# A decoder kernel with five reorderings at the seams of its stages, the main one in the retention

**Profile.** The page is one execution under the profiler, slowest core; times in us unless marked ns, Lnnn a source line. Parts: engine busy times, 40 slices in busy tenths (PEclk is TensorE's granted clock), DMA queues, the critical chain, the costliest instruction groups (busy, mean ns, idle before and its releaser), DMA issues. The chain is left out here.

```text
span 2136.9 us, 28800 instructions
## 1 busy us (share of the span) xinstructions
PE 1837.0 (86%) x8960; PEld 1072.8 (50%) x8960; DVE 1602.2 (75%) x4002; ACT 1066.4 (50%) x2736; POOL 629.7 (29%) x960
## 2 busy tenths in 40 slices
PE   6999999999998799999899999898987100799997
PEld 3344454444435477777644444674543100477775
DVE  4877867867853488888654989566887798799995
ACT  2466666666673566666434877342333200344443
POOL 5123123132112022222100630342233002377774
PEclk9899999999999999999999999999998555899999
DMA  8425144154110510000000000003010001000000
GB/s 194 86 55 96 31 71 82 28 86 85 18 61 20 172 63 1 2 1 1 1 0 0 0 0 0 20 0 97 6 31 19 19 0 30 10 16 16 16 16 18
DMA packets 57182, 78.54 MB, mean 37 GB/s; under 512 B 21460, under 2 KB 46411, under 8 KB 53323
## 3 DMA queue, kind: packets, MB, share of 16 engines
q1 hardware_dynamic: 54719, 76.36, 16.6%
q10 hardware_dynamic: 2316, 0.40, 0.1%
HBM read 49.28 MB, written 27.06 MB: 36 GB/s over the span
## 5 line engine op out<-in xcount | busy, mean ns | idle before, releaser
L551 DVE TENSOR_REDUCE nm<-banks 128x1 f32<-128x512 f32 (+3 forms) x608 | 369.0, 657 | 128.1 <-PE banks L747 102.9
L493 ACT ACTIVATE PT<-banks 128x512 f32<-128x512 f32 (+3 forms) x768 | 344.8, 493 | 189.9 <-PE banks L760 174.0
L760 PE MATMUL banks<-Qs,XT 99*128 99x512 bf16 (+3 forms) x768 | 248.8, 330 | 10.5 <-ACT PT L493 10.3
L1848 PE MATMUL banks<-XT,wguT 128*128 128x512 f32 x576 | 252.4, 601 | 4.8 <-DVE XT L1682 3.1
L743 PE MATMUL banks<-XT,Qs 96*128 96x512 bf16 (+3 forms) x768 | 235.4, 338 | 19.9 <-DVE nm L551 11.2
L1293 ACT ACTIVATE Pr<-banks,nmx 128x77 f32<-128x77 f32 x512 | 159.0, 330 | 83.4 <-DVE nmx L910 80.2
L426 POOL TENSOR_SCALAR_AFFINE_SELECT PT<-PT 128x512 f32<-128x512 f32 x128 | 81.6, 637 | 374.9 <-ACT PT L493 374.9
L1848 PEld LDWEIGHTS banks<-XT,wguT 128*128 128x128 f32 x576 | 110.9, 193 | 144.2 <-issue 133.1
L775 PE MATMUL banks<-PT,V 128*32 128x512 f32 (+3 forms) x1536 | 164.5, 500 | 0.1
L760 PEld LDWEIGHTS banks<-Qs,XT 99*128 99x128 bf16 x768 | 73.4, 98 | 174.1 <-ACT PT L493 121.8
L2698 PE MATMUL banks<-wguT,h_xqT 128*128 128x352 f32 x512 | 159.3, 465 | 0.1
(11 more groups left out here) (354 smaller groups left out, 3725.1 us busy)
## 6 DMA issues: line engine op xcount, KB each, us to landing
parts_d<-part SPq DMA_DIRECT2D x96, 128.0 KB, 2.4
Qs<-parts_d SPq DMA_DIRECT2D x96, 128.0 KB, 5.2
XT<-parts_d SPq DMA_DIRECT2D x16, 384.0 KB, 9.3
vw_d<-room SPq DMA_DIRECT2D x32, 154.0 KB
VW<-vw_d SPq DMA_DIRECT2D x12, 384.0 KB
X<-in_x_dram SPq DMA_DIRECT2D x4, 1024.0 KB, 11.0
XT<-parts_d SPq DMA_DIRECT2D x16, 256.0 KB, 6.1
out_dram<-vt_xo SPq DMA_DIRECT2D x32, 128.0 KB, 1.7
```

The lines of the kernel that those rows point to most:

```text
L493: act.activation(PT[:, K % 3, h, 0:n], scores_at(G, k, h)[:, 0:n], ACT.Exp, scale=HD0 ** -0.5).then_inc(exp_done, 1)
L551: dve.tensor_reduce(out, a, AX.X, ALU.max, negate=True).then_inc(s_maxed, 1)
L760: mm = pe.matmul(o[:, 0:q1 - q0], Ks[0:ROWSM, G % NG, h, j * P:(j + 1) * P], Qs[0:ROWSM, G % NG, h, q0:q1], start=True, stop=True)
L1848: mm = pe.matmul(ps[:, m, :], env.wguT[:, c, k, m * P:(m + 1) * P], env.XT[:, c, BLK * b:BLK * b + BLK], start=c == 0, stop=c == CH - 1)
```

**Old kernel.**

- time, median of 3 runs: 2140.57 us (2138.24 to 2140.59)
- the profiled execution: 2138.67 us, span 2136.9 us, mean granted TensorE clock 0.935
- TensorE busy over the span: 1837.0 us (86%)
- VectorE busy over the span: 1602.2 us (75%)
- ScalarE busy over the span: 1066.4 us (50%)
- retention, 1450 to 1650 us: TensorE busy 171.59 of 200 us, VectorE 157.35, ScalarE 64.48
- warping, 1666 to 1812 us: VectorE busy 131.63 of 146 us, TensorE 9.01

**Computes.**

```python
x = _layernorm(x + _L0_attn_ref(x, ...), axis=-1)              # self-attention, 16 heads
x = _layernorm(x + _L0_xattn_ref(x, ctx_1024, ...), axis=-1)   # cross-attention
x = _layernorm(x + _L0_ffn_ref(x, ...), axis=-1)               # quantised feed-forward
x = _layernorm(x + _L1_attn_ref(x, ...), axis=-1)              # retention
x = _layernorm(x + _L1_xattn_ref(ctx_1024, x), axis=-1)        # time warping
x = _layernorm(x + _L1_ffn_ref(x, ...), axis=-1)               # fp4 feed-forward

def _L0_ffn_ref(x, ...):                    # its scale is one maximum over all of x
    scale = max(max(abs(x)) / 32767, 1e-12)
    x = clip(round(x / scale), -32768, 32767) * scale
    ...

def _L1_attn_ref(x, decay, Wq, Wv, Wg, Wo, ln_gamma, ln_beta):
    q, v = x @ Wq.T, x @ Wv.T
    state = decay_scan(v, decay)            # state[t] = decay * state[t-1] + v[t]
    y = _layernorm(q * state, ln_gamma, ln_beta)
    return (y * silu(x @ Wg.T)) @ Wo.T

def _L1_xattn_ref(teacher_features, student_features):   # teacher: the context, student: x
    D = sqrt(max(aa + bb - 2 * a @ b.T, 0))  # 77 x 1024 distances
    R = dtw_cost(D); path = backtrack(R)     # then rows of the context are added along the path
    ...
```

**Change tried.** There are five parts.

1. Retention: the turning of half n's normalised sum, and ScalarE's copy of it into `XT`, move behind half n+1's y, and from banks 6 and 7 into banks 0 and 1, those of the v projection. The q projection goes ahead of the v projection. The turning of y no longer waits for that copy.
2. End of the retention: the square root of the distances' third group goes ahead of the last sum's copy, an Ln of one number is put behind that copy, and the distances' first two matmuls wait for the copy and no longer for its square.
3. Cross-attention: the loads of `VW` for batches 0 and 1, which stood between the stores to `vw_d`, move to the start of the next stage.
4. First feed-forward: the maximum over partitions goes through TensorE (two transposes) and VectorE in place of GpSimd's all-reduce, and the rounding of the first block of `XT` goes from the next block into this one.
5. Warping: the last four loads of `path` move from the end of its stage to the start of the next one.

```diff
@@ -835,7 +835,7 @@
...
-SLOTS_VW, VW_PARTS, LOADS_FROM = 8, 4, 20
+SLOTS_VW, VW_PARTS = 8, 4
...
@@ -982,12 +982,6 @@
...
                         k = n - first["vw"]
-                        if k == LOADS_FROM:
-                            for slot in vw_out:
-                                sp.wait_ge(slot, 16 * HX // SLOTS_VW)
-                            sp.wait_ge(bo_out, 16 * B)
-                        if LOADS_FROM <= k < LOADS_FROM + 2 * VW_PARTS:
-                            raw.load_vw(env, sp, (k - LOADS_FROM) // VW_PARTS, (k - LOADS_FROM) % VW_PARTS)
                         sp.wait_ge(kept[n % 2], n // 2 + 1)
...
@@ -1172,11 +1166,14 @@
...
             def _(sp):
-                for slot in env.cross_raw.vw_out:
-                    sp.wait_ge(slot, 16 * 2 * HX // SLOTS_VW)
-                for b in (2, 3):
-                    for part in range(VW_PARTS):
-                        env.cross_raw.load_vw(env, sp, b, part)
+                for half in range(2):
+                    for slot in env.cross_raw.vw_out:
+                        sp.wait_ge(slot, 16 * (half + 1) * HX // SLOTS_VW)
+                    if half == 0:
+                        sp.wait_ge(env.cross_raw.bo_out, 16 * B)
+                    for b in (2 * half, 2 * half + 1):
+                        for part in range(VW_PARTS):
+                            env.cross_raw.load_vw(env, sp, b, part)
                 env.f0_weights.load(sp, A)
...
@@ -1576,9 +1573,10 @@
...
         sb = lambda n, s, d=F32: ctx.enter_context(nc.sbuf_tensor("fw_" + n, s, d))
-        turned, kept, act_kept, free_again, reduced, spread, chain = (sem(n) for n in (
-            "turned", "kept", "act_kept", "free_again", "reduced", "spread", "chain"))
-        most, allmost = sb("most", [P, 1]), sb("allmost", [P, 1])
+        turned, kept, act_kept, free_again, reduced, spread, chain, crossed, widened, first_int = (sem(n) for n in (
+            "turned", "kept", "act_kept", "free_again", "reduced", "spread", "chain", "crossed", "widened", "first_int"))
+        most, row, wide = sb("most", [P, 1]), sb("row", [1, 1]), sb("wide", [1, P])
+        ROW, BACK = env.banks[0:1, 7, 0:P], env.banks[:, 6, 0:1]
         W = env.room
...
@@ -1590,19 +1588,27 @@
...
                 dve.tensor_reduce(most[:], env.amax[:], AX.X, ALU.max).then_inc(reduced, 1)
-                for n in range(1, 9, 2):
+                def copy(n):
                     dve.wait_ge(turned, n + 1)
                     dve.tensor_copy(copies[n], env.banks[:, n % 8, :]).then_inc(kept, 1)
+
                 step = Steps(dve, chain)
+                dve.wait_ge(crossed, 1)
+                step.then(dve.tensor_reduce(row[:], ROW, AX.X, ALU.max))
+                dve.tensor_copy(wide[:], row[:].broadcast_to((1, P))).then_inc(widened, 1)
+                copy(1)
                 dve.wait_ge(spread, 1)
-                step.then(dve.tensor_scalar(unit_x, allmost[:], 1.0 / QMAX, 1e-12, ALU.mult, ALU.max))
+                step.then(dve.tensor_scalar(unit_x, BACK, 1.0 / QMAX, 1e-12, ALU.mult, ALU.max))
                 step.then(dve.reciprocal(scale_x, unit_x))
+                copy(3)
+                x = env.XT[:, :, 0:BLK]
+                dve.tensor_scalar(x, x, scale_x, MAGIC, ALU.mult, ALU.add).then_inc(first_int, 1)
+                dve.wait_ge(first_int, 1)
+                dve.tensor_scalar(x, x, MAGIC, None, ALU.subtract).then_inc(first_int, 1)
+                copy(5)
+                copy(7)
                 dve.wait_ge(kept, 4)
-
-            @block.gpsimd
-            def _(pool):
-                pool.wait_ge(reduced, 1)
-                pool.partition_all_reduce(allmost[:], most[:], P, RMAX).then_inc(spread, 1)
+                dve.wait_ge(first_int, 2)
...
@@ -1614,6 +1620,14 @@
...
                 for n, (src, m, c) in enumerate(turns):
+                    if n == 4:
+                        pe.wait_ge(reduced, 1)
+                        pe.transpose(ROW, most[:], env.ident[:]).then_inc(crossed, 1)
+                    if n == 12:
+                        pe.wait_ge(widened, 1)
+                        pe.transpose(BACK, wide[:], env.ident[0:1, 0:1]).then_inc(spread, 1)
+                    if n == 24:
+                        pe.wait_ge(chain, 2)
                     if n == 32:
...
@@ -1676,7 +1690,7 @@
...
                 step = Steps(dve, x_int)
-                for b in range(NBLK):
+                for b in range(1, NBLK):
                     x = env.XT[:, :, BLK * b:BLK * (b + 1)]
...
@@ -1857,7 +1871,8 @@
...
                 for b in range(NBLK):
-                    pe.wait_ge(x_int, 2 * b + 2)
+                    if b > 0:
+                        pe.wait_ge(x_int, 2 * b)
                     for m in range(M0):
...
@@ -2038,7 +2053,8 @@
...
         aa = sb("aa", [KV, B])
-        tiny = sb("tiny", [KV, 1])
+        tiny, spare = sb("tiny", [KV, 1]), sb("spare", [KV, 1])
+        spared = sem("e_spared")
         D2 = env.room[0:KV, 0:4 * D].rearrange("p (u n) -> p u n", u=2)
...
@@ -2116,7 +2132,7 @@
...
                     for m in range(CH):
-                        dve.wait_ge(projected, 6 * n + m + 1)
+                        dve.wait_ge(projected, 6 * n + 2 + m + 1)
                         if m == 0 and after_start(n, 1):
...
@@ -2126,7 +2142,7 @@
...
                         dve.wait_ge(scanned, CH * n + m + 1)
-                        dve.wait_ge(projected, 6 * n + 2 + m + 1)
+                        dve.wait_ge(projected, 6 * n + m + 1)
                         dve.tensor_tensor(y[:, m, :], ps[:, 2 + m, :], state[:, m, :], ALU.mult).then_inc(y_done, 1)
...
@@ -2271,7 +2287,16 @@
...
+                def keep_sum(n):
+                    for pair in range(2):
+                        act.wait_ge(tail.xturned, 4 * n + 2 * pair + 2)
+                        act.activation(env.XT[:, :, bass.ds(4 * P * n + 2 * P * pair, 2 * P)].rearrange("p c (t q) -> p c t q", t=2),
+                                       ps[:, pair, :].rearrange("p (t c q) -> p c t q", t=2, c=CH), ACT.Copy).then_inc(tail.xkept, 2)
+                    square(n)
+
                 def step(n, half, last):
+                    if n > 0:
+                        keep_sum(n - 1)
                     for m in range(CH):
...
@@ -2285,16 +2310,13 @@
...
                         silus(n + 1)
-                    for pair in range(2):
-                        act.wait_ge(tail.xturned, 4 * n + 2 * pair + 2)
-                        act.activation(env.XT[:, :, bass.ds(4 * P * n + 2 * P * pair, 2 * P)].rearrange("p c (t q) -> p c t q", t=2),
-                                       ps[:, 6 + pair, :].rearrange("p (t c q) -> p c t q", t=2, c=CH), ACT.Copy).then_inc(tail.xkept, 2)
-                    square(n)
                     if n in (2, 4, 6):
...
                 root(3)
+                keep_sum(NBLK - 1)
+                act.activation(spare[:], tiny[:], ACT.Ln).then_inc(spared, 1)
                 clamp(NBLK - 1)
...
@@ -2311,6 +2333,8 @@
...
                                 pe.wait_ge(clamped, n - 2)
+                            if k == 0 and m == 0 and n >= 2:
+                                pe.wait_ge(tail.xkept, 4 * n - 4)
                             for c in range(CH):
...
@@ -2330,17 +2354,30 @@
...
                     pe.wait_ge(ctx_kept, CH)
-                    pe.wait_ge(sq_done, m + 1)
+                    pe.wait_ge(tail.xkept, 4 * m + 4)
                     pe.wait_ge(scanned, min(CH * (m + 2) + 1, CH * NBLK))
...
                         pe.matmul(o, cT[:, c, b * KV:(b + 1) * KV], env.XT[:, c, BLK * m:BLK * m + BLK], start=c == 0, stop=False)
+                    pe.wait_ge(sq_done, m + 1)
                     for c in range(CH):
...
-                project(0, (0, 1, 2))
+                def turn_sum(n):
+
+                    if n == 0:
+                        pe.wait_ge(ctx_kept, CH)
+                    else:
+                        pe.wait_ge(clamped, n)
+                    for t in range(4):
+                        pe.wait_ge(tail.fin, 4 * n + t + 1)
+                        for c in range(CH):
+                            mm = pe.transpose(ps[:, t // 2, (t % 2) * D + c * P:(t % 2) * D + (c + 1) * P], tail.xo[:, t, c * P:(c + 1) * P], env.ident[:])
+                        mm.then_inc(tail.xturned, 1)
+
+                project(0, (1, 0, 2))
...
@@ -2348,13 +2385,14 @@
...
                             pe.wait_ge(tail.added, 4 * n)
-                            pe.wait_ge(tail.xkept, 4 * n)
                         for c in range(CH):
...
                             mm.then_inc(y_turned, 2)
+                    if n > 0:
+                        turn_sum(n - 1)
                     if not last:
-                        project(n + 1, (0, 1))
+                        project(n + 1, (1, 0))
                     pe.wait_ge(z_done, 4 * n + 4)
...
@@ -2375,14 +2413,8 @@
...
-                    pe.wait_ge(tail.added, 4 * n + 4)
-                    for t in range(4):
```

(30 more changed lines are left out.)

**Forecast.** No engine was full in the retention: a chain passed between engines, with VectorE nearly the bound after the change. Terms 8.4 - 1.8 + 2.6 + 4 + 1.2 + 3.5 = 17.9 us gave 2123 us, range 2115 to 2132.

**Outcome.** Change in run time: -0.64%.

The changed kernel took 2125.7 us (median of 4 runs, 2124.85 to 2129.25) against 2140.3 us for the kernel before (4 runs): ratio 0.9936, 95% interval [0.9921, 0.9952]. By the ratio that is 13.7 us less; the two medians differ by 14.6.

What follows compares the result with a forecast made beforehand.

Steps and rivals of the forecast that it cites:

- The seams of SyncE: Before cross-attention, eight loads between stores: 4 us if loads land in time; in the warping, four path loads: 3.5 us.
- The first rounding: Feed-forward: the first rounding, 0.75 us and as much for the second step, leaves the path; 1.2 us gained.
- The two transposes: Feed-forward: cost of some 0.3 us set against the rounding that leaves the path.
- The term that was mis-sized: Retention: 1.2 us on each of seven seams between halves (8.4), less 1.8 at the start, plus 2.6 at the end.
- The wait of 1.03 us ahead of the addition: Retention: example of VectorE idle time that could be got back; 1.2 us was put on each of seven seams.
- The late copy: Retention halves with a root: ScalarE copies the sum late; part of a feared cost of 2 us in each half.
- The forecast's other side: Retention: scan waits for v, sum copied late, 2 us per half; with late VW loads about 2146 us; slower: 0.03.
- The first half: Retention's start: projecting q ahead of v costs some 1.8 us.
- The end: Retention's end: distances start about 1.3 us earlier and the 1.28 us table load leaves the chain; 2.6 us gained.

Runs made afterwards that it cites:

- the parts at the seams alone: Kernel before with only parts 3, 4 and 5 (VW loads, first feed-forward, path loads): 2131.08 us, ratio 0.9953.

**Why the forecast of 2123 us was near, and which terms were off.**

The main cause of the measured outcome is the three seams and not the retention. With the parts at the seams alone the kernel took 2131.08 us against 2141.29, 10.2 us less. With the retention's parts alone it took 2137.75, 3.5 us less, which the spread of the runs does not tell from nothing (ratio 0.9968 to 1.0005); there the trace has to decide.

That the total came so near is in part luck. Between the two traces the retention gave 3.8 us where the forecast had 9.2, and 4.1 us that no term had, 2.8 in the projections of the feed-forward and 1.3 behind them, made up for most of what was missing.

- **The seams of SyncE.** The forecast said that eight loads between the stores, and four loads at the end of the warping, hold back the block's end by their issue, 4 and 3.5 us. Measured: from the first product of values and output weights to the first exponential of the cross-attention, 31.5 to 32.5 us with the loads between the stores and 27.4 to 28.1 without; and from the warping's start to the last stage's first matmul, 146.6 against 143.1 to 143.4. Both terms hold, and nothing waited later for the moved loads: the cross-attention took 327.2 to 328.5 us in all kernels.
- **The first rounding** was to leave the path for 1.2 us; from the first transpose of the feed-forward's weights to its first gate projection the time went from 9.9 to 10.2 us to 8.1 to 9.0, about 1.4. The two transposes, put at some 0.3 us, took 0.42 and 0.26, but lengthened nothing: from the first transpose to the end of ScalarE's last copy of the weights it is 7.6 us before and 7.7 after. In the trace before, GpSimd's all-reduce ended 6.0 us after the maximum that it starts from; through TensorE the scale's first instruction starts 3.0 us after it, early enough to round within that block. The Trainium skill, Perfetto Trace Analysis, Optimizing GPSIMD Operations, says to prefer other engines where possible; these two numbers agree.
- **A gain that no term had.** The same part shortened TensorE's idle time ahead of the gate projection from 3.11 us to 1.57 to 2.20. Behind 3.11 us the projection's first 7 us ran at a granted clock of 0.57 to 0.58, mostly the lower level of 1.2 GHz; behind the shorter wait at 1.00, 2.4 GHz. That gave 3.0 us at the sixteenth matmul, in five kernels out of five, and the whole stretch of projections went from 257.8 to 259.4 us to 253.6 to 255.2. In the kernel before its first matmuls read:

```profile
1074.76 3.78 PE L1848 MATMUL banks<-XT,wguT 128*128 128x512 f32 x4 [3.11 <-DVE XT L1682]
```

  That the length of the wait is what did it was not tried by itself. The forecast priced the wait and not what the wait does to the clock behind it. The Trainium skill, TensorE: Matmul & The Clock Gate, HAM oscillation — how this bites in real kernels, says that a wait ahead of a group of matmuls can send the engine to the lower clock, so that the group starts cold; the trace agrees.
- **The term that was mis-sized: 1.2 us on each of seven halves, less 1.8 us at the start, plus 2.6 us at the end, 9.2 us in all.** The retention gave 3.8 us between the two traces (208.7 to 205.0): the seven halves gave 6.4 us for 8.4, the start cost 4.5 for 1.8, and the end gave 1.9 for 2.6. The mechanism is as forecast where VectorE has idle time: y no longer waits, and halves 2, 4 and 6, counted from 0, fall from 21.83, 23.52 and 23.53 us to 19.93, 20.87 and 19.93, more than forecast. But halves 1, 3 and 5 rose by 0.96, 0.35 and 0.60 us, and half 7 stayed, 22.95 to 22.82. The step that failed is to take one gain for every half. The wait of 1.03 us ahead of the addition, by which the forecast measured it, stands in half 4. In halves 3 and 5 VectorE also does three products of a square root, and it had little idle time to give back: in the trace before, apart from its waits for GpSimd's reciprocal roots (1.41 and twice 0.44 us), it had none over 0.1 us in half 3 and 0.24 and 0.11 us in half 5. The forecast had seen that VectorE quantises weights between the steps, and still put the same gain on each half. VectorE in half 3 of the changed kernel (timeline):

```profile
1526.88 2.68 DVE L2500 TENSOR_TENSOR g_W<-g_W,g_magic 128x2240 f32<-128x2240 f32 x1
1529.48 1.41 DVE L2153 BATCH_NORM_STATS2 r_st<-banks 128x6 f32<-128x256 f32 x4
1530.82 0.36 DVE L2158 BATCH_NORM_AGGREGATE r_mv<-r_st 128x2 f32<-128x6 f32 x4
1532.60 1.90 DVE L2161 TENSOR_SCALAR r_z<-banks,r_mv,r_rstd 128x256 f32<-128x256 f32 x4 [1.42 <-POOL r_rstd L2233]
1534.41 1.21 DVE L2141 TENSOR_TENSOR_SCAN r_state<-r_lam,banks 128x512 f32<-128x512 f32 x1
1535.87 1.22 DVE L2141 TENSOR_TENSOR_SCAN r_state<-r_lam,banks 128x512 f32<-128x512 f32 x1 [0.25 <-PE banks L2339]
1537.01 1.26 DVE L2146 TENSOR_TENSOR r_y<-banks,r_state 128x512 f32<-128x512 f32 x2
1538.19 1.28 DVE L2167 TENSOR_TENSOR r_zg<-r_zg,r_sg 128x512 f32<-128x512 f32 x2
1539.39 1.21 DVE L2180 TENSOR_TENSOR room<-room,r_inv 77x1024 f32<-77x1024 f32 x1
1540.64 1.22 DVE L2181 SCALAR_TENSOR_TENSOR r_inv<-room,r_inv 77x1024 f32<-77x1024 f32 x1
1541.89 1.22 DVE L2182 SCALAR_TENSOR_TENSOR room<-r_inv,room 77x1024 f32<-77x1024 f32 x1
1543.04 2.48 DVE L2503 TENSOR_TENSOR g_W<-g_W,g_magic 128x2240 f32<-128x2240 f32 x1
1545.44 0.74 DVE L1403 TENSOR_TENSOR rt_r<-banks,X 128x256 f32<-128x256 f32 x2
```

  But for the waits of 1.42 us for GpSimd's root and 0.25 us for v, one instruction follows the other; the two of quantising (L2500, L2503) take 5.2 us and the three of the root 3.7. With the quantising left out of both kernels, halves 2 to 7 took 21.8 us each before the change, and halves 2, 4 and 6 took 19.9 after it; half 7 then fell to 19.5, so its gain too was lost to VectorE's load.
- **The late copy.** The forecast's other side held that ScalarE's square root would delay its copy of the sum, and that the scan would wait for v, for 2 us in each half. In the halves with a root this was there, but small. ScalarE's root ahead of the copy kept the v projection waiting for 1.27 us, and VectorE's scans for v 0.25 us in half 3 and 1.07 in half 5; put back behind the copy, it gave 0.35 and 1.27 us in halves 3 and 5, and the retention took 203.0 us in place of 205.0. Without VectorE's quantising the late copy was the limit: 21.8 us with the root ahead, 20.3 with it behind.
- **The first half,** half 0, was to cost 1.8 us. Counted from the end of its first 24 projections, its last sum came after 21.6 to 21.7 us in the changed kernel and with the retention alone, and after 18.9 to 19.0 with the retention as before: 2.7 us. About 1.7 of them are the output matmuls, 5.41 us at a granted clock of 0.57 to 0.58 in their first 4 us, against 3.72 at 1.00; they stand behind an idle time of 1.89 us against 1.34. The projections themselves took longer too, in the kernel before and in the changed one:

```profile
1453.87 10.54 PE L2315 MATMUL banks<-XT,r_WT 128*128 128x512 f32 x24 [1.26 <-PEq L2053]
...
1447.49 12.43 PE L2339 MATMUL banks<-XT,r_WT 128*128 128x512 f32 x24 [1.26 <-PEq L2069]
```

  The granted clock over the first 11 us was 1.00 in the kernel before and 0.83 in the changed one. But with the seams alone, and the retention untouched, they took 12.5 us at 0.82, so these 1.9 us are not the retention's; what sets the clock there stays open. Against that kernel, which starts as slowly, the retention's parts gave 5.4 us (210.4 to 205.0).
- **Half 1** lost 1.0 us. VectorE splits the context at its start, and its z comes 9.4 us behind the last sum in both traces, however early y is turned. So TensorE only waits longer for z, and its transposes behind that wait ran at a granted clock of 0.50 and no longer 1.00, first in the kernel before and then in the changed one:

```profile
1494.83 1.09 PE L2361 MATMUL banks<-ident,r_z 128*128 128x128 f32 x8 [2.13 <-DVE r_z L2145]
...
1492.92 1.97 PE L2399 MATMUL banks<-ident,r_z 128*128 128x128 f32 x8 [4.04 <-DVE r_z L2161]
```

  The output matmuls behind them start 1.0 us later, counted from the last sum (17.1 us against 16.1), which is the whole loss of this half in these traces. Without VectorE's quantising the half lost 1.5 us, with a wait of 2.7 us against 0.8; that this is all of it there was not tried.
- **The end** gave 1.9 us and not 2.6, from the last sum to the last product (15.31 to 13.43 us). The table load left the chain, 1.28 us. The distances began 1.1 us sooner behind the last sum, but ended only 0.6 us sooner (7.9 us behind it against 8.4).

Two things stay open. The stretch behind the projections of the feed-forward was about 1 us shorter with the seams' parts (115.3 to 115.9 us against 116.0 to 116.6), and no run isolates why. And the code ahead of all five parts took 704.6 us in the trace before and 706.7 to 707.9 in the other seven, though it is the same in all, so this one trace starts 2 to 3 us ahead for no reason in the change.

**What to carry to other kernels.**

Before a wait is priced by its length, count in each half of the loop the idle time of the engine that comes next: only where it has some can the time shorten, so one half's gain is not to be multiplied by their number. At a barrier between stages, look for the engine that arrives last; transfers that the next stage can issue in time are best issued there. A shorter wait ahead of a long row of matmuls can return more than its own length, when the row then starts at the full clock; and a reordering that lengthens TensorE's wait elsewhere can lose part of its gain the same way, as the first output matmuls did here, 5.41 us against 3.72.

**What the runs showed of the hardware.**

The length of the idle time alone does not tell the clock behind it. The first 7 us of the gate projection ran at 1.00 behind 1.57 to 2.20 us of idle time and at 0.57 to 0.58 behind 3.11, but the first 4 us of the retention's first output matmuls ran at 0.57 to 0.58 behind 1.89 us and at 1.00 behind 1.34. In both places it came out the same in every kernel that had the same idle time. The 24 projections at the start of the retention, on the other hand, took 10.5 us in two of eight kernels, at a granted clock of 1.00 over their first 11 us, and 12.4 to 12.7 in the others, at 0.80 to 0.83, behind the same wait of 1.26 us.
